# ScalarE's gelu table load placed behind the copies of the last contexts

**Profiler page.** How to read it: one execution, slowest core, us unless ns; L and a number is a source line. 1 busy time by engine, 2 the same in 40 slices (tenths; PEclk the granted TensorE clock), 3 DMA queues, 4 the chain that set the end, 5 groups by cost and what they waited for, 6 DMA issues and landing times.

```text
span 99.9 us, 2428 instructions; the slowest of 8 cores (98.2 to 99.9 us)
## 1 busy us (share of the span) xinstructions
PE 91.5 (92%) x807; PEld 61.2 (61%) x807; DVE 68.2 (68%) x213; ACT 53.3 (53%) x126; POOL 45.0 (45%) x106
## 2 busy tenths in 40 slices
PE   4899989999999999999999777999999999999950
PEld 1352253755767545344354346878879999999940
DVE  3855969997857989998224003896456799876861
ACT  3116655473457858978978496117866710323300
POOL 6400995010895869998987400350233002223230
PEclk9999999999999999999999999999999999999999
DMA  1450375333000000000300000000000000000001
GB/s 13 138 166 24 95 116 67 42 93 150 2 3 8 0 2 5 0 8 1 80 7 0 0 0 0 7 0 0 0 0 7 0 3 0 0 0 7 26 26 53
DMA packets 2787, 2.86 MB, mean 29 GB/s; under 512 B 856, under 2 KB 2232, under 8 KB 2776
## 3 DMA queue, kind: packets, MB, share of 16 engines
q1 hardware_dynamic: 2344, 2.06, 9.3%
q0 software_dynamic: 288, 0.40, 2.0%
q10 hardware_dynamic: 144, 0.26, 0.8%
HBM read 1.64 MB, written 0.26 MB: 19 GB/s over the span
## 4 chain that ended last, share of the span: by engine, by line
PE 60%; POOL 17%; DVE 6%; ACT 5%; issue 5%; DMA 3%; POOLq 1%; ACTq 0%
POOL scales L470 7%; PE bank_s L1196 5%; POOL probs L487 5%; PE bank_s L1157 4%; POOL nrm L459 3%; PE bank_misc L900 3%; DMA w<-w_in 3%; PE bank_s L822 3%; PE bank_s L1206 3%; PE bank_misc L1196 2%; PE bank_s L1113 2%; PE bank_s L958 2%; PE bank_s L1096 2%; PE bank_misc L1142 2%; PE bank_s L832 2%
## 5 line engine op out<-in xcount | busy, mean ns | idle before, releaser
L577 ACT ACTIVATE probs<-bank_s 128x512 f32<-128x512 f32 x40 | 21.7, 597 | 5.3 <-PE bank_s L1011 1.9
L496 POOL TENSOR_TENSOR rstd<-var_eps,minus_half 128x1 f32<-128x1 f32 x16 | 8.8, 551 | 32.3 <-DVE var_eps L755 32.1
L695 DVE TENSOR_REDUCE row_max<-bank_s 128x4 f32<-128x512 f32 x16 | 10.6, 686 | 2.4 <-PE bank_s L980 2.4
L693 DVE TENSOR_REDUCE row_max<-bank_s 128x1 f32<-128x512 f32 x16 | 10.4, 684 | 1.3 <-PE bank_s L980 1.3
L1022 PE MATMUL bank_ctx<-probs,v_aug 128*9 128x512 f32 (+3 forms) x128 | 11.0, 434 | 0.1
L758 DVE TENSOR_SCALAR xn<-bank_s,mv,rstd 128x128 f32<-128x128 f32 x16 | 6.5, 407 | 2.3 <-POOL rstd L496 2.2
L487 POOL TENSOR_SCALAR_AFFINE_SELECT probs<-probs 128x512 f32<-128x512 f32 x12 | 7.5, 632 | 1.3 <-ACT probs L577 1.3
L979 PE MATMUL bank_s<-causal_x,ident_x 64*128 64x256 bf16 (+1 forms) x40 | 7.7, 251 | 0.0
L470 POOL TENSOR_SCALAR scales<-scales,eps_scaled,nrm 3x1 f32<-3x1 f32 x20 | 6.7, 335 | 1.6
L749 DVE BATCH_NORM_STATS2 stats<-bank_s 128x6 f32<-128x128 f32 x16 | 4.7, 296 | 3.5 <-PE bank_s L1106 2.9
L613 ACT ACTIVATE hid<-bank_s,b 128x128 f32<-128x128 f32 x16 | 4.5, 376 | 4.8 <-PE bank_s L1157 4.8
(11 more groups left out here) (210 smaller groups left out, 233.0 us busy)
## 6 DMA issues: line engine op xcount, KB each, us to landing
wi<-wi_in SPq DMA_DIRECT2D x1, 576.0 KB, 4.6
wabc<-wabc_in SPq DMA_DIRECT2D x1, 384.0 KB, 3.4
qk<-parts SPq DMA_DIRECT2D x6, 64.0 KB
qk<-parts POOLq DMA_DIRECT2D x6, 64.0 KB, 4.2
xT<-xT_in ACTq DMA_DIRECT2D x1, 256.0 KB, 3.6
out<-xn SPq DMA_DIRECT2D x4, 64.0 KB, 1.6
qk<-max_rows SPq DMA_DIRECT2D x12, 2.0 KB
w<-w_in SPq DMA_DIRECT2D x1, 80.0 KB, 3.2
```

Of the source, the lines that this page charges most:

```text
L496: nc.gpsimd.tensor_tensor(rstd[:, stage, i:i + 1], var_eps[:, stage, i:i + 1], minus_half[:, :], ALU.pow)._wait_ge(s_eps[stage], i + 1).th ...
L577: nc.scalar.activation(prob_tile(n, kind, pp, u), bank_s2[:, k % 3, :], ACT.Exp, scale=SCALE)._wait_ge(s_s2, k + 1).then_inc(s_exp, 1)
L693: best = v.tensor_reduce(row_max[:, n, FIRST_MAX + 3, pp, u:u + 1], scores, AX_X, ALU.max)
L695: best = v.tensor_reduce(row_max[:, n, 0:THIRDS + 1, pp, u], scores.rearrange("p (t c) -> p t c", c=P), AX_X, ALU.max)
```

**Old kernel.**

| | us |
|---|---|
| median of 3 runs | 101.28 (101.11 to 101.57) |
| the profiled execution, its own time | 101.42 |
| its span, slowest of 8 cores | 99.9 (98.2 to 99.9) |
| busy: TensorE, its weight loads, VectorE, ScalarE, GpSimd | 91.5, 61.2, 68.2, 53.3, 45.0 |
| the table load at L598, once per core | 1.28 |
| its place in the chain that ended last, core 0 | 58.76 to 60.04 |
| granted TensorE clock of the cores | 0.983 to 1.0 |

**Reference program.**

```python
x = layernorm(x + causal_attention(x))       # 16 heads of 8, latent keys and values, then @ W_O
x = layernorm(x + gelu((x @ U1) @ V1 + b1) @ U2 @ V2 + b2)
x = layernorm(x + recurrence(x))             # h = h @ A.T + x @ B.T; y = h @ C.T, A, B, C spectrally normalised
x = layernorm(x + (silu(x @ Wg.T) * (x @ Wu.T)) @ Wd.T)
```

**Change tried.** In ScalarE's program `gelu_table()` stands behind `copy_last_ctx(1)` and not in front of `copy_last_ctx(0)`. Nothing else differs, on any engine.

```diff
             exp(37); exp(38); copy_spectral(7); exp(39); scale_w(3); scale_w(1); scale_w(0); scale_w(2)
-            gelu_table(); copy_last_ctx(0); copy_last_ctx(1); copy_power(0); copy_ctx_back(0)
+            copy_last_ctx(0); copy_last_ctx(1); gelu_table(); copy_power(0); copy_ctx_back(0)
             copy_ctx_back(1); gelu(0); gelu(1); copy_low(0); gelu(2); copy_low(1); gelu(3); copy_low(2)
```

**Outcome.** The edit saved 0.8% of the run time.

| | before | after |
|---|---|---|
| median, us | 101.33 (101.11 to 101.98, 5 runs) | 100.78 (100.46 to 102.63, 5 runs) |
| ratio, 95% interval | | 0.992 (0.989 to 0.994) |
| from the start of the four weight scalings to the end of the span, eight cores, us | 42.34 to 42.43, mean 42.40 | 41.52 to 41.65, mean 41.58 |

A forecast was written before the change was run, and what follows sets the result against it. The prediction took ScalarE to bound the kernel around the change. From 101.28 us it subtracted 0.69 to get 100.59, then allowed a little loss: 100.65 us, range 100.25 to 101.05.

The forecast's parts named there:

- The ready inputs: Last context copies on ScalarE: their products end at 58.26 us, before the load begins, so the copies wait for ScalarE alone.
- The cap: Copy of the first matrix power on ScalarE: held by the load until 60.81, so 0.69 us is gained, not 1.23.
- The size: Context copies start at about 58.76, 1.40 us earlier; the first power's copy moves from 61.50 to 60.81, 0.69 us.
- A second figure: TensorE, held by its residual matmuls, begins the context transposes at about 59.35; the first power's product is ready at 60.27.
- The end: Behind the stretch, the waits through TensorE and VectorE have no term fixed in time, so all of 0.69 us should last.
- The way to slower: One more 1.28 us table load behind the context copies turns -0.69 into +0.59, giving 101.87 us; chance of slower 0.04.

**Why the prediction was right, and where one term was short.**

**The main cause.** In the kernel before, ScalarE spent 1.28 us on the gelu table load while the last attention contexts lay ready in PSUM and TensorE idled 1.24 us for them. The change lets the two context copies go first. From the start of the four weight scalings to the end of the span every core then took 41.52 to 41.65 us instead of 42.34 to 42.43, 0.82 us less on the mean, and the kernel took 0.992 of its time (0.989 to 0.994).

**The ready inputs.** The prediction took it from the timeline that the context products end before the load begins, so that the copies wait for ScalarE alone. That held: with the load out of their way they started 1.17 us behind the start of the scalings, in place of 2.69, with no idle time before them.

**The cap.** The prediction said that the load is not free behind the copies: it would hold the copy of the first matrix power, and only this copy's shift would reach the end, not the larger one of the contexts. That held for this change and was shown by moving the load alone. With the load last, in front of the first gelu, where ScalarE idles anyway, the stretch (from the start of the scalings to the end of the span) fell by a further 0.63 us to 40.95 and the kernel took 99.97 us, 0.986 of the time before. With it between the context copies, half of the contexts was copied 1.5 us later, the copy of the power started no later than with the change, and 0.22 us were lost again. With it one copy further back than in the change, the power went 0.66 us earlier but the output projection idled 0.86 us for the transposed contexts, and the stretch rose to 42.05. So the copy of the power sets the end where the change puts the load; with the load in these last two places the contexts do.

**The size.** The step that was off is where the context copies start: the prediction had them at 58.76, 1.40 us earlier than before, and from there summed up a gain of 0.69 us at the copy of the power. They started at 58.65 on the same core, 1.51 us earlier, with the scalings at the same place to 0.01 us. A copy behind another activation starts some 0.1 us before that one has ended (58.65, where the chain has the last scaling end at 58.75), whereas the table load starts after the end of what is before it (59.32 against 59.30). The prediction had put the copy where the load had stood, and so carried this 0.1 us along. With it the sum of 0.69 us is 0.80, and 0.79 was measured at the copy of the power and 0.82 over the stretch. The Trainium skill, "ScalarE: Activation LUTs", section "What ACT_TABLE_LOAD costs", has the same overlap: "Back-to-back ACTIVATEs overlap by ≈ 93 ns", and the traces here agree. The same section puts a switch of tables at 1.28 us for the load and 1.38 us for a drain with it. Here the first number holds on every core of all six traces and the second is not seen: on core 0 of the kernel before the last scaling ends at 58.74, the load starts at 58.76 and the next activation at 60.05. From the end of the scaling to the next activation that is 1.31 us, not the page's 2.66.

A second figure was off and did not enter the sum. The prediction had TensorE held by its residual matmuls until 59.35 and the power product ready at 60.27. The transposes of the contexts started at 59.20 and the product was there at 60.03. As the copy of the power waited for ScalarE until 60.72, this changed nothing here; with the load put last it shows, since that copy then starts 2.58 us behind the scalings.

**The end.** That nothing behind this stretch takes the gain back also held: 0.79 us at the copy of the power became 0.82 at the end of the span. The chain from there on is TensorE and VectorE in turn. The time of 100.65 us that was named lay 0.13 us under the median of 100.78, and that is in part luck. The stretch gained 0.13 us more than the 0.69 that were summed up, while the median of the slowest core fell by only 0.55 us (101.33 to 100.78), and by 0.65 (101.44 to 100.79) when the same change was run again.

If the stretch is the same in the runs that have no trace, the 0.27 and 0.17 us between these and the 0.82 lie ahead of it, where the two kernels have the same instructions. One thing differs there from core to core: in the traces some cores have TensorE at the level of 1.2 GHz instead of 2.4 (granted clock 0.5) for 3.4 us between 31 and 38 us from the start, two cores before the change, three with it, four when it was run again. Over the runs compared, the cores with a mean granted clock of 0.983 or less, as these have, were 41 of 112 before, 16 of 32 with the change and 21 of 32 when it was run again, and in the kernel before they had a span of 99.6 us against 99.1 for the others. TensorE had been busy without a break from 20 us on ahead of this fall (core 5 before, core 0 after), but also on core 0 before, where the clock did not fall. From the start of the scalings to TensorE's last matmul the granted clock is 1.0 on every core of all six traces, so the stretches can be compared. That the slower clock ahead of the stretch is what the medians lack was not tested and stays open.

**The way to slower.** A second table load between the copies did not appear: between the scalings and the first gelu every core of every kernel has one ACT_TABLE_LOAD, and the plain copies run on either side of it.

**What to carry to other kernels.**

A load ahead of its use belongs in idle time of its own engine, and its place is found by asking for each instruction behind it whether its input comes before the load would end. Moving it behind the first two waiting copies gave 0.8 us; the next copies got their inputs while the load ran or soon after, and moving it behind those too gave 0.6 us more, while a stop halfway between (behind the copy of the power, in front of the transposed contexts) gave back 0.5. So read on to the first instruction with an idle bracket longer than the load (here the first gelu, with 3.71 us), and put it there. Of the five places tried in this kernel that was the best one.

A stretch that all cores pass alike, measured from one event to the end, tells 0.2 us apart where the time of the slowest core, with its spread ahead of the stretch, needs many runs for it. It says nothing of what happens ahead of the stretch, so the time of the whole kernel is given beside it (here 0.55 and 0.65 us against 0.82).

**What the runs showed of the hardware.**

A table load of ScalarE costs a little more than its own row. On core 0 of the changed kernel the second context copy ends at 59.30 and the copy of the power starts at 60.72, 1.42 us later: the load is 1.28 us of it, the small gelu 0.11 before the next can start, and some 0.03 lie between them. Two copies side by side (60.72 and 60.98) overlap by 0.11 instead, so the load and its small gelu put the copy off by some 1.53 us.

TensorE loses about 0.1 us more than its idle time when a group's first weights come late. With the load behind the copy of the power, the weight load and the matmuls of the first projections start together, at 62.38, and the group takes 0.71 us; for the next group the weights are loaded from 63.27, 0.11 us ahead of the matmuls at 63.38, and it takes 0.61. In the kernel with the change alone, the first group takes 0.61 us too. The ends of matmuls are modelled in the profile, but VectorE agrees: its statistics, which read the group's results, start 0.53 us behind the late group. With the load between the two context copies, where the weights were loaded ahead of the group (62.13, the group at 62.24), they start 0.42 behind it (62.66), and VectorE had been free since 62.52. That the weight load in front of the first matmul is the whole of this 0.1 us was read from the rows and not tested by itself.
